# Attention on one Trainium2 core: pairs of probability tiles summed into one buffer by accumulating transfers ahead of the row sum

**Trace summary.** The page is one execution under the profiler, slowest core; times in us unless marked ns, Lnnn a source line. Parts: engine busy times, 40 slices in busy tenths (PEclk is TensorE's granted clock), DMA queues, the critical chain, the costliest instruction groups (busy, mean ns, idle before and its releaser), DMA issues. The chain is left out here.

```text
span 3501.0 us, 51040 instructions
## 1 busy us (share of the span) xinstructions
PE 3396.4 (97%) x18640; PEld 2095.0 (60%) x18640; DVE 2300.8 (66%) x4925; ACT 1734.1 (50%) x3363; POOL 1951.9 (56%) x709
## 2 busy tenths in 40 slices
PE   7999999999999799999999999999999999999699
PEld 6887887887887344544554554554554554554287
DVE  6554555555455687787787787787787787786122
ACT  4333333333333156666666666666666666666421
POOL 1212121211122377787787777777787787787743
PEclk9999999999999699999999999999999999999899
DMA  5343234333423723313313313313313313300277
GB/s 159 109 136 94 85 118 130 91 90 117 128 88 94 145 54 73 80 43 73 82 40 73 82 40 73 82 40 73 83 40 73 83 40 73 82 19 10 81 264 253
DMA packets 219739, 314.50 MB, mean 90 GB/s; under 512 B 17632, under 2 KB 84192, under 8 KB 219488
## 3 DMA queue, kind: packets, MB, share of 16 engines
q1 hardware_dynamic: 211040, 294.46, 31.6%
q10 hardware_dynamic: 8448, 16.78, 1.3%
HBM read 176.43 MB, written 134.22 MB: 89 GB/s over the span
## 5 line engine op out<-in xcount | busy, mean ns | idle before, releaser
L749 POOL TENSOR_TENSOR probs<-probs 128x2048 f32<-128x2048 f32 (+3 forms) x432 | 1556.6, 3605 | 507.5 <-ACT probs L770 484.6
L770 ACT ACTIVATE probs<-scores_t 128x512 f32<-128x512 f32 (+3 forms) x2560 | 1229.3, 535 | 858.6 <-PE scores_t L887 449.2
L820 DVE TENSOR_REDUCE m_part<-scores 128x1 f32<-128x512 f32 x1536 | 953.5, 681 | 210.0 <-PE scores L873 206.0
L873 PE MATMUL scores<-k_stack,q_stack 96*128 96x512 f32 (+2 forms) x2560 | 1035.6, 409 | 34.8 <-DMA v_group<-v_all 18.6
L887 PE MATMUL scores_t<-q_stack,k_stack 97*128 97x512 f32 (+2 forms) x2560 | 1005.1, 398 | 10.8 <-ACT probs L770 6.0
L887 PEld LDWEIGHTS scores_t<-q_stack,k_stack 97*128 97x128 f32 x2560 | 484.8, 190 | 538.9 <-ACT probs L770 271.5
L825 DVE CUSTOM_DVE_ANT_0 junk<-scores,tri 128x128 f32<-128x128 f32 (+3 forms) x1024 | 466.1, 488 | 224.4 <-PE scores L873 208.5
L901 PE MATMUL o_ps<-probs,v_group 128*32 128x512 f32 (+3 forms) x5120 | 600.9, 541 | 0.4 <-ACT probs L770 0.4
L873 PEld LDWEIGHTS scores<-k_stack,q_stack 96*128 96x128 f32 x2560 | 502.0, 197 | 116.3 <-DVE m_part L820 42.4
L210 POOL TENSOR_TENSOR x_block<-x_block,bias 128x512 f32<-128x512 f32 x68 | 137.6, 2051 | 625.6 <-DVE xn L328 625.6
L464 PE MATMUL ring<-a_hi,w_hi 128*128 128x512 f32 x768 | 305.0, 397 | 7.1 <-DVE f_out L438 3.0
(11 more groups left out here) (86 smaller groups left out, 3290.4 us busy)
## 6 DMA issues: line engine op xcount, KB each, us to landing
q_stack<-q_hi SPq DMA_DIRECT2D x128, 256.0 KB, 4.5
k_stack<-k_hi SPq DMA_DIRECT2D x128, 256.0 KB, 6.2
x_block<-in_x SPq DMA_DIRECT2D x17, 1024.0 KB, 6.5
q_hi<-st_hi SPq DMA_DIRECT2D x64, 256.0 KB, 2.6
q_lo<-st_lo SPq DMA_DIRECT2D x64, 256.0 KB, 3.3
k_hi<-st_hi SPq DMA_DIRECT2D x64, 256.0 KB, 3.5
k_lo<-st_lo SPq DMA_DIRECT2D x64, 256.0 KB, 4.3
v_all<-v_st SPq DMA_DIRECT2D x64, 256.0 KB, 2.3
```

What stands on the lines that cost most here:

```text
L749: nc.gpsimd.tensor_tensor(acc[:, :, col:], acc[:, :, col:], tile[:, :, col:], ALU.add)\
L770: nc.scalar.activation(pr[BUF[x]][:, h, col:], sT[(x * HG + h) % NS][:, col:], ACT.Exp, scale=SCALE).then_inc(ex_done, 1)
L820: nc.vector.tensor_reduce(dst, mx[s][:], AX_X, ALU.max).then_inc(mx_freed, 1)
L873: nc.tensor.matmul(dst[:, 0:w], qs[(g * NB + j) % NQ][0:QK_ROWS, h, r * P:(r + 1) * P], ks[g % 2][0:QK_ROWS, h, c * BLK:c * BLK + w], star ...
```

**Starting point.**

- median of 3 runs: 3510.2 us (3506.71 to 3510.84)
- profiled execution: 3502.68 us, span 3501.0 us
- mean granted TensorE clock: 0.988
- TensorE (PE) busy: 3396.4 us, 97%
- VectorE (DVE) busy: 2300.8 us, 66%
- ScalarE (ACT) busy: 1734.1 us, 50%
- GpSimd (POOL) busy: 1951.9 us, 56%
- matmuls of the row sums, s_ps: 1664, 217.5 us busy

**Reference program.**

```python
xn = layernorm(x)                                   # x: (4, 2048, 512) f32
q, k, v = (einsum('bse,ae->bsa', xn, W) for W in (W_q, W_k, W_v))   # 16 heads of 32
scores = einsum('bhqd,bhkd->bhqk', q, k)
scores = where(causal, scores, -inf)
attn = softmax(scores / sqrt(32), axis=-1)
ctx = einsum('bhqk,bhkd->bhqd', attn, v)
out = x + einsum('bsa,oa->bso', ctx, W_o) + b_o + ffn(xn)
```

**Modification.** In the units j = 2 and j = 3 the inner pairs (two for j = 2, the first three of four for j = 3) no longer have a total of their own. Two steps after the pair's last tile GpSimd issues a transfer that adds the pair's buffer to that of the unit's first pair, each after the one before it has landed. That first buffer is held to the end of the unit and summed one step past the unit's last tile. The fourth inner pair of j = 3 keeps its own total. A merged pair's buffer comes free when its transfer has landed; the plan of the buffers counts four steps for that.

```diff
-    SUM_AT = 3
+    SUM_AT, MERGE_AT, MERGE_STEPS = 3, 2, 4
+    ALONE = (NB - 1, (NB - 1) * TT - 4)
+    INTO, MERGE_OF, SUM_STEP = {}, {}, {}
+    for s, seg in enumerate(SEG):
+        g, j, kt, n = step(seg[0])
+        if kt == 0:
+            base = s
+        if kt > 0 and len(seg) == 2 and (j, kt) != ALONE:
+            INTO[s], MERGE_OF[s] = base, len(MERGE_OF)
+            SUM_STEP[base] = g * NSTEP + S0[j] + STEPS[j]
+        else:
+            SUM_STEP[s] = seg[-1] + SUM_AT
...
     for x in range(NX_STEP):
         slot = min(range(NPR), key=lambda s: until[s][0])
...
-        until[slot] = (seg[-1] + SUM_AT + 1 if x == seg[0] else x + 3, x)
+        if x != SEG[s][0]:
+            free = x + 3
+        elif s in INTO:
+            free = SEG[s][-1] + MERGE_AT + MERGE_STEPS
+        else:
+            free = SUM_STEP[s] + 1
+        until[slot] = (free, x)
...
+                def merge(s):
+                    pool.wait_ge(tile_added, ADD_OF[SEG[s][-1]] + 1)
+                    if MERGE_OF[s]:
+                        pool.wait_ge(merged, MERGE_OF[s] * 16)
+                    nc.gpsimd.dma_start(pr[BUF[SEG[INTO[s]][0]]][:].rearrange("p h q -> p (h q)"),
+                                        pr[BUF[SEG[s][0]]][:].rearrange("p h q -> p (h q)"),
+                                        accum_op=ALU.add).then_inc(merged, 16)
+
                 for x in range(END):
                     if x in ADD_OF:
                         add_tile(x)
+                    s = SEG_OF.get(x - MERGE_AT)
+                    if s in INTO and SEG[s][-1] == x - MERGE_AT:
+                        merge(s)
...
                             act.wait_ge(tile_added, ADD_OF[before] + 1)
                             act.wait_ge(pv_done, before + 1)
+                        elif before is not None and SEG_OF[before] in INTO:
+
+                            act.wait_ge(merged, (MERGE_OF[SEG_OF[before]] + 1) * 16)
+                            act.wait_ge(pv_done, before + 1)
                         elif before is not None:
 
-                            act.wait_ge(sm_done, SEG_OF[before] + 1)
+                            act.wait_ge(sm_done, SUM_NO[SEG_OF[before]] + 1)
...
                     pe.wait_ge(tile_added, ADD_OF[seg[-1]] + 1)
-                    side_by_side(s_ps, seg[0], [ones[:]] * HG, kt == 0, unit_ended(seg[-1]) is not None)\
+                    if s in LAST_MERGE:
+                        pe.wait_ge(merged, (LAST_MERGE[s] + 1) * 16)
+                    side_by_side(s_ps, seg[0], [ones[:]] * HG, s in FIRST_SUM, unit_ended(seg[-1]) is not None)\
                         .then_inc(sm_done, 1)
...
-                            s = SEG_OF.get(x - SUM_AT)
-                            if s is not None and SEG[s][-1] == x - SUM_AT:
+                            for s in SUMS_AT.get(x, []):
                                 total(s)
```

More of the change, by code:

```diff
@@ L589, in attention @@
             ADD_OF[x] = len(ADD_OF)
-    SUM_AT = 3
+    SUM_AT, MERGE_AT, MERGE_STEPS = 3, 2, 4
[10 more added lines that the diff above has]
+            SUM_STEP[s] = seg[-1] + SUM_AT
+    SUM_NO = {s: n for n, s in enumerate(sorted(SUM_STEP, key=lambda s: (SUM_STEP[s], s)))}
+    FIRST_SUM = {min((s for s in SUM_NO if step(SEG[s][0])[:2] == divmod(u, NB)), key=SUM_NO.get)
+                 for u in range(NG * NB)}
+    SUMS_AT = {}
+    for s in SUM_NO:
+        SUMS_AT.setdefault(SUM_STEP[s], []).append(s)
+    LAST_MERGE = {base: MERGE_OF[s] for s, base in INTO.items()}
     BUF, HELD_BY, until = [], [], [(0, None)] * NPR
@@ L593, in attention @@
         slot = min(range(NPR), key=lambda s: until[s][0])
-        seg = SEG[SEG_OF[x]]
+        s = SEG_OF[x]
         BUF.append(slot)
         HELD_BY.append(until[slot][1])
-        until[slot] = (seg[-1] + SUM_AT + 1 if x == seg[0] else x + 3, x)
+        if x != SEG[s][0]:
[5 more added lines that the diff above has]
+        until[slot] = (free, x)
     END = NX_STEP + NORM_AT + 2
@@ L643, in attention @@
         tile_added = sem("tile_added")
+        merged = sem("pair_merged")
         sm_done = sem("sum_done")
@@ L794, in _ @@
                     if u is not None:
-                        act.wait_ge(sm_done, SEG_OF[x - 3] + 1)
+                        act.wait_ge(sm_done, SUM_NO[SEG_OF[x - 3]] + 1)
                         nc.scalar.activation(s_sb[u % 2][:], s_ps[:], ACT.Copy).then_inc(s_cp, 1)
@@ L916, in total @@
                     g, j, kt, n = step(seg[0])
-                    if kt == 0 and s > 0:
+                    if s in FIRST_SUM and s > 0:
                         pe.wait_ge(s_cp, g * NB + j)
                     pe.wait_ge(tile_added, ADD_OF[seg[-1]] + 1)
-                    side_by_side(s_ps, seg[0], [ones[:]] * HG, kt == 0, unit_ended(seg[-1]) is not None)\
+                    if s in LAST_MERGE:
+                        pe.wait_ge(merged, (LAST_MERGE[s] + 1) * 16)
+                    side_by_side(s_ps, seg[0], [ones[:]] * HG, s in FIRST_SUM, unit_ended(seg[-1]) is not None)\
                         .then_inc(sm_done, 1)
```

**Predicted.** The prediction took TensorE to bound the kernel where the change acts. From 3510 us it took off 84 us for removed totals and added 15 us for waits and contention, giving 3441 us, range 3418 to 3520 us.

**Effect.** Slower: a run takes 0.64% more time than it did.

The changed kernel takes 3528.33 us (median of 5 runs, 3525.22 to 3536.53) against 3506.71 us for the kernel before in runs beside it (5 runs). The ratio is 1.0064 with a 95% interval of 1.005 to 1.0077: slower by 0.6%. The profiled execution took 3536.33 us.

A forecast was written before the change was run, and what follows sets the result against it.

The forecast's parts named there:

- 84 us saved: On TensorE's path: removing five totals in each of 16 groups, 80 of 208, at 1.05 us each saves 84 us.
- 15 us of waits: Added to the time for waits on buffers and a little more contention, most of the transfers' time being taken as hidden: 15 us.
- TensorE bounds this stage: Where the change acts, TensorE was said to be busy over 99 of every 100 us at the full granted clock.
- The price of a total: In the row sums on TensorE: 190 totals take 198.8 us, so each was priced at 1.05 us.
- The transfer was estimated at 7 to 10 us: The added 1 MB accumulating transfers issued by GpSimd: reading both buffers, they were put above loads of 6.1 to 6.5 us.
- The slow transfer of 13 us: Way to a slower kernel: at 13 us GpSimd falls behind, the 84 us are lost, near 3545 us; chance of slower 0.21.
- The step that failed: At the unit's end: the first buffer's sum comes some seven steps after the last issue, hiding most of the transfers' time.
- room for four steps: In the buffer plan: four steps, 13 us, are allowed for a transfer, which was estimated at 7 to 10 us.

**Why the prediction was wrong.**

The forecast was 3441 us, from 84 us saved and 15 us of waits; measured was 3528.33 us against 3506.71 us.

The main cause: in the units j = 2 (12 steps, one for each tile of 128 keys) the second of two accumulating transfers lands after TensorE has reached the sum that reads its target. TensorE then stands in its ordered list for 1.5 to 4.0 us in each of 16 groups, 39.8 us together, and in twelve of them its granted clock falls to half (1.2 GHz) for 3.4 to 10.2 us. Together this costs 4.9 us in a group, 78 us in all, more than the totals that were saved. With the second transfer of j = 2 taken out, and all else as in the change, the kernel took 3465.11 us, 0.987 of the kernel before.

Point by point:

- That TensorE bounds this stage held: every removed total shortened its step.
- The price of a total (the sum of one buffer by matmuls with ones), 1.05 us from the busy time of the group, was too high: the step without one is 0.85 to 0.86 us shorter. The busy time of the group is therefore not the time that it adds, as its matmuls overlap with their neighbours: in the trace before, every total begins 0.18 us before the matmuls ahead of it end. 80 totals are 69 us and not 84.
- The transfer was estimated at 7 to 10 us, and 7.0 to 9.3 us was measured (median 7.2). The slow transfer of 13 us, named as the way to a slower kernel, did not occur; the kernel became slower with transfers as quick as forecast.
- The step that failed: "the sum of the first buffer comes some seven steps after the last issue, so most of this is hidden". Seven is the distance in the list for j = 3; in j = 2 the list leaves five. And a place in GpSimd's list is not a time. In one group, the sixth, TensorE came to the sum 15.9 us after it began the step behind which GpSimd's list has the transfer. GpSimd was late by then: 3.8 us until that step's exponentials were there, 4.6 us for the add ahead of the issue and 2.5 us for the landing of the first transfer. The second was issued at 1941.29 us, 5.1 us before TensorE came to the sum, and needed 7.6 us. In the unit j = 3 of the group before, the last of the three transfers landed at 1867.0 us and the sum began at 1869.9 us, so a row of three was hidden and a row of two was not. The term of 15 us for waits and contention came to 94 us by the steps of the traces: 78 us at this sum and the step behind it, and 16 us in small pieces. Merging only in j = 3 gave 3480.32 us, only in j = 2 3552.83 us.
- The buffers were taken to have room for four steps. They did not have it in j = 2: with the sum moved two steps later TensorE's wait for the transfer went, but its waits for ScalarE grew from 7.9 to 24.5 us, as ScalarE waits for buffers that GpSimd's adds behind the second transfer set free; the kernel took 3503.78 us and not the 3450 us that the wait and the half clock would have given back. Issuing the transfers ahead of the adds brought the landing in time for the sum and gave 3519.65 us, with TensorE waiting 48.7 us for the adds. Neither the reader moved nor the issue moved gave the loss back; leaving the second transfer out did.
- The clock was left out of the forecast. Where it stayed at full speed, the first two steps of j = 3 took 8.1 to 8.8 us; where it fell, 10.8 to 13.5 us; before the change they took 5.5 us. In the trace before, the clock is at full speed from 1193 to 3292 us, and the mean over the whole execution is 0.988 against 0.973; other executions of the kernel before had 0.980 to 0.988, of the changed kernel 0.973 to 0.976. The Trainium skill, in "TensorE: Matmul & The Clock Gate", section "HAM oscillation — how this bites in real kernels", tells of a kernel in which a wait for data in every tile makes the clock fall each time, so that the price is paid again and again; this trace agrees in part, with 12 falls at 16 such waits.

What stays open: with the sum moved two steps later 3.0 of the 4.9 us in a group remained, and how they divide between the waits for late adds and the half clock was not measured. The later sum and the earlier issue were not tried together.

**What to carry to other kernels.**

When work moves to an asynchronous transfer, find when the issuing engine will really come to the issue, behind its own adds and behind the transfer before, and compare the landing with the first reader on the engine that bounds the kernel; a distance in list steps does not tell it. Here taking out the one transfer that lands late was worth more than moving its reader, as adds and buffers wait on the same chain. A removed group of overlapping matmuls is worth what a step gets shorter (here 0.86 us), not its busy time (1.05 us), and a short stall of TensorE that recurs can cost about twice its length: here 39.8 us of waits came with 78 us lost.

**What the runs showed of the hardware.**

In the changed kernel an accumulating transfer of 1 MB from buffer to buffer on the chip landed in 7.0 to 9.3 us (median 7.2), near a plain load of 1 MB from memory (6.5 us), and took 0.85 to 0.98 us of GpSimd for its issue. One that waited for the transfer before was issued 0.54 us after that one had landed. The Trainium skill, in "DMA: Bandwidth & Descriptors", section "Anatomy of one DMA — SWDGE (gpsimd) path", gives a fit of about 2.0 us plus the bytes at 436 GB/s for transfers issued by GpSimd, an estimate of 4.4 us for 1 MB; the accumulating ones measured here take longer, and the measurement decides.

The granted clock fell for waits of a few microseconds, and not for all: 1.5 to 2.3 us of idle time in four groups left it at 1.00, 1.9 to 4.0 us in twelve had it at 0.50 for 3.4 to 10.2 us. A wait of 2.25 us left it and one of 1.94 us did not, so the length of the wait alone does not tell. Executions of one kernel differ in their clock, and the slower ones have the lower clock: with the transfers issued ahead of the adds, ten runs had mean clocks of 0.971 to 0.983 and times of 3534.69 to 3500.61 us.
